# Segment sums scattered with an add onto the nodes' product rows, in a graph network of four blocks

## The edit

The scatter in the loop of sums and the one in the closing now add onto `d_y`, which gets the spare rows. `t_agg`, its clearing, the closing's gather and addition, and the load of `t_agg` go. The totals stage loads `d_y` alone, 8 steps ahead, and copies it into the tile with the column of ones; ScalarE's copy back into `held` goes. The rows of messages and sums are 96 wide instead of 97.

```diff
-    d_y = dram("d_y", [N, D])
+    d_y = dram("d_y", [N + SPARE, D])
-    t_agg = dram("t_agg", [N + SPARE, AGG])
...
+                sp.dma_start(d_y[N:N + SPARE, :].rearrange("(p t) d -> p (t d)", p=P), zero[:, 0:SPARE // P * D])\
+                    .then_inc(s_z.sem, 16)
...
-                    table = t_agg.rearrange("(p t) d -> p (t d)", t=(N + SPARE) // P)
-                    w = 2 * CLEAR * AGG
-                    for c in range(8):
-                        pool.dma_start(table[:, c * w:(c + 1) * w].rearrange("p (a w) -> p a w", a=2),
-                                       blank[:, :, :]).then_inc(s_clear.sem, 16)
-                        for t in range(c * ET // 8, (c + 1) * ET // 8):
...
+                    for t in range(ET):
...
     def aggregate_phase(name, held, gram, lo, hi):
...
-                    if t.after(4):
-                        sp.wait_ge(s_cp.sem, s_cp.at(t.s - 3))
-                        sp.nop(nofuse=True)
-                        sp.wait_ge(s_st.sem, s_st.at(t.s - 3))
-                        sp.nop(nofuse=True)
-                    in_two(sp, held[:, bass.ds(t.s * K, K), :], rows(d_y, t.s), s_y[t.c % 4])
-                    in_two(sp, c[:, t.c % 4], rows(t_agg, t.s), s_c[t.c % 4])
+                    if t.after(8):
+                        sp.wait_ge(s_h.sem, s_h.at(t.s - 7))
+                        sp.nop(nofuse=True)
+                    in_two(sp, held[:, bass.ds(t.s * K, K), :], rows(d_y, t.s), s_y[t.c % 8])
...
-                    dve.memset(c[:, t.c % 4, :, D], 1.0)
-                    dve.tensor_tensor(c[:, t.c % 4, :, 0:D], c[:, t.c % 4, :, 0:D], held[:, bass.ds(t.s * K, K), :],
-                                      ALU.add).then_inc(s_h.sem, 1)
+                    if t.after(4):
+                        dve.wait_ge(s_st.sem, s_st.at(t.s - 3))
+                    dve.tensor_copy(c[:, t.c % 4, :, 0:D], held[:, bass.ds(t.s * K, K), :]).then_inc(s_h.sem, 1)
...
     def scatter_step(pool, sums, sig, s):
...
-            pool.indirect_dma_start(out=t_agg, out_offset=GATHER(ap=out_idx[:, s * K + k:s * K + k + 1], axis=0),
-                                    in_=sums[:, k, :], in_offset=None).then_inc(sig.sem, 16)
+            pool.indirect_dma_start(out=d_y, out_offset=GATHER(ap=out_idx[:, s * K + k:s * K + k + 1], axis=0),
+                                    in_=sums[:, k, :], in_offset=None, compute_op=ALU.add).then_inc(sig.sem, 16)
...
     def close_segments(name, tail):
...
-                pool.indirect_dma_start(out=row[:, 0, :], out_offset=None, in_=t_agg,
-                                        in_offset=GATHER(ap=fix_idx[:, :], axis=0)).then_inc(s_g.sem, 16)
-                pool.wait_ge(s_dve.sem, s_dve.at(2))
+                pool.wait_ge(s_dve.sem, s_dve.at(1))
                 pool.nop(nofuse=True)
-                pool.indirect_dma_start(out=t_agg, out_offset=GATHER(ap=fix_idx[:, :], axis=0), in_=row[:, 1, :],
-                                        in_offset=None).then_inc(s_s.sem, 16)
+                pool.indirect_dma_start(out=d_y, out_offset=GATHER(ap=fix_idx[:, :], axis=0), in_=carry[:, :],
+                                        in_offset=None, compute_op=ALU.add).then_inc(s_s.sem, 16)
```

More of the change, by code:

```diff
@@ L43 @@
 WHOLE = P // 16 * 16
-CLEAR = (N + SPARE) // P // 16
 EP = ET + K
@@ L331, in places @@
             away, fin = sb("pl_away", [P, ET + 1]), sb("pl_fin", [P, ET + 1])
-            zero = sb("pl_zero", [P, (N + SPARE) // P])
+            zero = sb("pl_zero", [P, max((N + SPARE) // P, SPARE // P * D)])
             slot = sb("pl_slot", [P, 4])
@@ L345, in _ @@
                 sp.wait_ge(s_dve.sem, s_dve.at(1))
-                sp.dma_start(t_pos.rearrange("(p t) a -> p (t a)", p=P), zero[:, :]).then_inc(s_z.sem, 16)
-                sp.wait_ge(s_z.sem, s_z.at(16))
+                sp.dma_start(t_pos.rearrange("(p t) a -> p (t a)", p=P), zero[:, 0:(N + SPARE) // P]).then_inc(s_z.sem, 16)
+                sp.dma_start(d_y[N:N + SPARE, :].rearrange("(p t) d -> p (t d)", p=P), zero[:, 0:SPARE // P * D])\
+                    .then_inc(s_z.sem, 16)
+                sp.wait_ge(s_z.sem, s_z.at(32))
             @block.vector
@@ L401, in places @@
         s_dev.base += 1
-        s_z.base += 16
+        s_z.base += 32
     def gather_places(pool, sig, lo, hi):
@@ L625, in node_phase @@
             if kind == "first":
-                blank = sb("blank", [P, 2, CLEAR * AGG])
-                s_clear, s_placed = signal("cleared"), [signal(f"scatter_{b}") for b in range(2)]
+                s_placed = [signal(f"scatter_{b}") for b in range(2)]
             pT = ctx.enter_context(nc.psum_tensor(f"{name}_pT", [D, R_pT, 2, 512], F32))
@@ L670, in _ @@
                         dve.memset(zeros[:, :], 0.0)
-                    if kind == "first":
-                        dve.memset(blank[:, :, :], 0.0)
                     dve.memset(wide[:, :], 0.0).then_inc(s_set.sem, 1)
@@ L1000, in _ @@
                 def _(pool):
-                    table = t_agg.rearrange("(p t) d -> p (t d)", t=(N + SPARE) // P)
-                    w = 2 * CLEAR * AGG
-                    for c in range(8):
-                        pool.dma_start(table[:, c * w:(c + 1) * w].rearrange("p (a w) -> p a w", a=2),
-                                       blank[:, :, :]).then_inc(s_clear.sem, 16)
-                        for t in range(c * ET // 8, (c + 1) * ET // 8):
[L1008 to L1013, removed]
+                    for t in range(ET):
+                        sg = s_placed[t // K % 2]
+                        if t % K == 0 and t >= 2 * K:
+                            pool.wait_ge(sg.sem, sg.at(16 * K * (t // K // 2)))
+                        pool.indirect_dma_start(out=t_pos, out_offset=GATHER(ap=out_idx[:, t:t + 1], axis=0),
+                                                in_=place[:, t:t + 1], in_offset=None).then_inc(sg.sem, 16)
                     for b in range(2):
@@ L1085, in node_phase @@
         if kind == "first":
-            s_clear.base += 16 * 8
             for b in range(2):
@@ L1106, in aggregate_phase @@
             zeros = ctx.enter_context(nc.sbuf_tensor(f"{name}_zeros", [P, AGG], F32))
-            s_y = [signal(f"store_a{b}") for b in range(4)]
-            s_c = [signal(f"store_b{b}") for b in range(4)]
-            s_h, s_st, s_z, s_cp = signal("h_ready"), signal("summed"), signal("setup"), signal("pool_ready")
+            s_y = [signal(f"held_load_{r}") for r in range(8)]
+            s_h, s_st, s_z = signal("h_ready"), signal("summed"), signal("setup")
             s_pos = signal("placed")
@@ L1115, in load, with take @@
                 def load(t):
-                    if t.after(4):
-                        sp.wait_ge(s_cp.sem, s_cp.at(t.s - 3))
+                    if t.after(8):
+                        sp.wait_ge(s_h.sem, s_h.at(t.s - 7))
                         sp.nop(nofuse=True)
-                        sp.wait_ge(s_st.sem, s_st.at(t.s - 3))
-                        sp.nop(nofuse=True)
-                    in_two(sp, held[:, bass.ds(t.s * K, K), :], rows(d_y, t.s), s_y[t.c % 4])
-                    in_two(sp, c[:, t.c % 4], rows(t_agg, t.s), s_c[t.c % 4])
-                pipeline(sp, NSTEP, [(0, load)], 4)
+                    in_two(sp, held[:, bass.ds(t.s * K, K), :], rows(d_y, t.s), s_y[t.c % 8])
+                pipeline(sp, NSTEP, [(0, load)], 8)
             @block.vector
             def _(dve):
[L1128 to L1132, removed]
-                    dve.memset(c[:, t.c % 4, :, D], 1.0)
-                    dve.tensor_tensor(c[:, t.c % 4, :, 0:D], c[:, t.c % 4, :, 0:D], held[:, bass.ds(t.s * K, K), :],
-                                      ALU.add).then_inc(s_h.sem, 1)
-                pipeline(dve, NSTEP, [(0, add)], 4)
+                dve.memset(zeros[:, :], 0.0)
+                dve.memset(c[:, :, :, :], 1.0).then_inc(s_z.sem, 1)
+                dve.wait_ge(s_z.sem, s_z.at(1))
+                def take(t):
+                    dve.wait_ge(s_y[t.c % 8].sem, s_y[t.c % 8].at(32 * (t.turn(8) + 1)))
+                    if t.after(4):
+                        dve.wait_ge(s_st.sem, s_st.at(t.s - 3))
+                    dve.tensor_copy(c[:, t.c % 4, :, 0:D], held[:, bass.ds(t.s * K, K), :]).then_inc(s_h.sem, 1)
+                pipeline(dve, NSTEP, [(0, take)], 8)
             @block.gpsimd
@@ L1141, in _ @@
                 gather_places(pool, s_pos, lo, hi)
[L1143 to L1149, removed]
             @block.tensor
@@ L1161, in _ @@
                 gram_edge(pe, gram, zeros, False)
-        for sg in s_y, s_c:
-            for r, x in enumerate(sg):
-                x.base += 32 * len(range(r, NSTEP, 4))
+        for r, x in enumerate(s_y):
+            x.base += 32 * len(range(r, NSTEP, 8))
         s_z.base += 1
-        for x in (s_h, s_st, s_cp):
+        for x in (s_h, s_st):
             x.base += NSTEP
@@ L1201, in close_segments @@
         with ExitStack() as ctx:
[L1202 to L1205, removed]
```

(22 more changed lines are left out.)

## The computation

```python
h = (x @ W).reshape(N, H, D)
e = leaky_relu((h . a_src)[src] + (h . a_dst)[dst])
alpha = softmax of e over the edges (and the own loop) of each dst
out = segment_sum(h[src] * alpha, dst).mean(over heads) + b
x = relu(batch_norm(out over all nodes)) + x
```

## Baseline

| what | value |
|---|---|
| median of 3 runs | 6827.59 us |
| the profiled execution's own time | 6836.47 us |
| its span in the profile | 6834.4 us |
| busy POOL / DVE / PE / ACT | 4513.3 / 3635.0 / 3182.2 / 2096.3 us |
| HBM read / written | 510.97 / 423.04 MB |

### Profiler output for the unedited kernel

One profiled execution on the slowest core, in us unless ns is written; L12 is line 12 of the kernel. 1 busy time (PEld: TensorE's weight loads), 2 busy tenths in 40 slices (PEclk: granted clock), 3 DMA queues, 4 the chain that ended last, 5 costly groups with the idle time before them and its releaser, 6 DMA issues. The chain is left out here.

```text
span 6834.4 us, 70049 instructions
## 1 busy us (share of the span) xinstructions
PE 3182.2 (47%) x15168; PEld 2606.2 (38%) x15168; DVE 3635.0 (53%) x9838; ACT 2096.3 (31%) x4702; POOL 4513.3 (66%) x3287
## 2 busy tenths in 40 slices
PE   3643334755644446546632444046656665724300
PEld 3531112345622223345522334035655665624300
DVE  4420006635500046439956766896555877666654
ACT  3532222211111112125534555064223554501000
POOL 5747774777877737766668882355846841378687
PEclk7555556767755557665555555555556787856555
DMA  7941110167722211478879995154545876867732
GB/s 156 214 121 36 35 35 18 33 173 192 230 51 51 51 27 34 97 174 219 219 175 222 244 242 148 23 143 121 139 112 155 246 226 199 257 144 193 177 78 67
DMA packets 803366, 936.74 MB, mean 137 GB/s; under 512 B 506807, under 2 KB 592256, under 8 KB 801527
## 3 DMA queue, kind: packets, MB, share of 16 engines
q1 hardware_dynamic: 609616, 754.95, 42.3%
q0 software_dynamic: 193536, 179.63, 12.2%
HBM read 510.97 MB, written 423.04 MB: 137 GB/s over the span
## 5 line engine op out<-in xcount | busy, mean ns | idle before, releaser
L1184 POOL DMA_INDIRECT t_agg<-edges_sums,out_idx x400 | 476.1, 1190 | 292.7 <-DVE edges_sums L1484 171.4
L1376 DVE TENSOR_TENSOR edges_zr<-edges_xs,edges_xd 125x768 f32<-125x768 f32 x50 | 47.9, 958 | 1148.6 <-DMA edges_xd<-t_h,dst_idx 551.9
L1643 POOL DMA_INDIRECT totals<-t_c,now_idx x400 | 516.0, 1290 | 191.7 <-issue 121.3
L1566 PE MATMUL edges_pY<-edges_w,edges_zc 96*125 96x384 f32 x800 | 404.9, 676 | 214.8 <-DVE edges_msg L1505 176.7
L1395 PE MATMUL edges_pT<-ident,edges_zr 125*96 125x125 f32 x400 | 94.2, 416 | 621.9 <-DVE edges_es L1380 621.9
L1566 PEld LDWEIGHTS edges_pY<-edges_w,edges_zc 96*125 96x125 f32 x800 | 202.6, 262 | 414.9 <-DVE edges_msg L1505 215.7
L2263 POOL DMA_INDIRECT out_dram<-out_x,fin_idx x201 | 272.5, 1356 | 98.1 <-issue 97.5
L1505 DVE SCALAR_TENSOR_TENSOR edges_msg<-edges_pY,edges_al,edges_msg 125x96 f32<-125x96 f32 x1200 | 296.2, 309 | 76.2 <-ACT edges_msg L1550 75.2
L2083 POOL DMA_INDIRECT edges_x<-t_v,now_idx x200 | 294.0, 1470 | 58.1 <-issue 57.8
L1395 PEld LDWEIGHTS edges_pT<-ident,edges_zr 125*96 125x96 f32 x400 | 73.1, 194 | 666.4 <-issue 563.8
L407 POOL DMA_INDIRECT place<-t_pos,src_idx x200 | 264.8, 1324 | 93.1 <-issue 86.5
(11 more groups left out here) (515 smaller groups left out, 11217.8 us busy)
## 6 DMA issues: line engine op xcount, KB each, us to landing
t_g<-third_out SPq DMA_DIRECT2D x50, 700.0 KB
agg_c<-t_agg SPq DMA_DIRECT2D x100, 339.5 KB
held<-d_y SPq DMA_DIRECT2D x100, 336.0 KB
fourth_in<-t_g SPq DMA_DIRECT2D x100, 336.0 KB
t_agg<-first_blank POOLq DMA_DIRECT2D x8, 2462.9 KB, 19.1
t_h<-first_h SPq DMA_DIRECT2D x50, 364.0 KB
t_x<-second_h SPq DMA_DIRECT2D x50, 364.0 KB
e_rx<-own_xd SPq DMA_DIRECT2D x26, 672.0 KB
```

The source lines that it names most:

```text
L1184: pool.indirect_dma_start(out=t_agg, out_offset=GATHER(ap=out_idx[:, s * K + k:s * K + k + 1], axis=0), in_=sums[:, k, :], in_offset=None) ...
L1566: last = pe.matmul(pY[:, k, 0:H * D], zc[:, t.b, g, (k % HALF) * P:(k % HALF + 1) * P], w[:, :], start=True, stop=True)
L1643: pool.indirect_dma_start(out=rows_[:, t, :], out_offset=None, in_=table, in_offset=GATHER(ap=now_idx[:, t:t + 1], axis=0)).then_inc(s_g[r ...
```

## Timing with the edit

New time over old: 1.0319, so slower.

The changed kernel takes 7046.64 us, the median of 4 runs (7045.19 to 7055.4), against 6832.53 us for the kernel before beside it. The ratio is 1.0319, with a 95% interval from 1.0302 to 1.0335: slower by 214 us, where 98 us less had been forecast. The profiled execution has a span of 7044.6 us, 210.2 us more than before.

A forecast was written before the change was run, and what follows sets the result against it. The prediction took POOL to pace the loops of sums and limit the totals stages, and DMA to nearly fill the first stage. 6827.6 - 65 - 44 - 8 + 20 gave about 6730 us, range 6670 to 6920.

The forecast's parts named there:

- nearly the same issue, plus 0.05 us: Two loops of sums: each of 400 adding scatters issues 0.05 us longer than a plain one, plus 20 us in all.
- the multiplier, 40 us for each 0.1 us: Two loops of sums: each 0.1 us of longer issue per scatter costs 40 us over 400 scatters.
- some 117 us of gain forecast elsewhere: Outside the loops of sums: minus 65 us in the first stage, 44 in the totals stages, 8 in the closings.
- Its case for the other side: Loops of sums: reading before each write costs POOL or its queue 0.5 us a scatter, 200 us, ending near 6910; slower 0.28.
- What paces the loops: Two loops of sums: POOL sets the pace, 400 scatters at 1.187 us with 0.30 us of issue between, 298 us a loop.
- the sums are ready before POOL wants them: Loops of sums: sums are ready some 3 us before POOL wants them, so a slightly later landing costs nothing.
- The first stage: Start of the kernel, DMA nearly full: without 19.7 MB of clearing it ends near 360 us instead of 425, minus 65 us.
- POOL's scatters of positions until about 337 us: First stage: POOL still issues 200 scatters of positions at 1.49 us, 298 us, from 39 to about 337 us.
- 50 steps of the node pipeline at 5.85 us: Near the first stage's end: the node pipeline runs each of its 50 steps in 5.85 us, 293 us in all.
- no longer short of data: Near the first stage's end: the node pipeline no longer lacks data and runs a step in 5.85 us.
- The totals stages: Two stages with half the loads: POOL's 100 place gathers stay the limit, 150 us for 173, minus 44 us together.
- The closings: Two closings after the loops: each loses a gather and an add, 4 us each, minus 8 us.

## Afterwards

### Why the prediction was wrong

The kernel became slower because POOL sets the pace of the two loops that scatter the sums, and an indirect scatter that adds holds POOL for 1.98 us where a plain one holds it for 1.19 us. There are 400 of them, and between them POOL waits for nothing but 0.30 us of issue, so the two loops grew from 597 to 918 us, by 320 us. With the add alone taken out of the changed kernel the time fell from 7046.6 to 6721.4 us; with the add alone put into the kernel before it rose from 6831.0 to 7146.5 us.

- **The step that failed** was "nearly the same issue, plus 0.05 us" for an adding scatter, a term of plus 20 us. It came to 0.79 us and plus 320 us. The traces before had no adding scatter, and the prediction said so, yet it gave the likeliest case next to nothing for it. It also had the multiplier, 40 us for each 0.1 us. The break-even could have been read: with some 117 us of gain forecast elsewhere, 0.29 us a scatter eats all of it, a quarter more on an instruction of 1.19 us. Its case for the other side, 0.5 us more a scatter and 6910 us, put the cost in the right place, POOL's time for each scatter, and made it too small; the upper end of the range, 6920 us, lies just above it. That case gave the read of the old row as the reason. The runs show that the add makes the instruction longer; which part of its work does so stays open.
- **What paces the loops was right.** Once a loop runs, POOL waits only for its own issue, before and after. That the sums are ready before POOL wants them also held, with more room: about 3 us ahead before and 9 us after (the step at 1286 us has its sums at 1277 us). VectorE waited 125 us in both loops for scatters to land before, and 403 us after, which is the longer pace seen from the other side and costs nothing by itself. VectorE's waits for the scatters, in us and times, before and then after:

```profile
  DVE edges_sums L1484: 124.5, 46
```

```profile
  DVE edges_sums L1454: 402.9, 46
```

- **The first stage was right in kind and mis-sized, minus 65 us for minus 89 us.** Its DMA was nearly full, 20 MB of clearing went, and the first edge gather, which follows the stage, started at 342 instead of 431 us. The prediction put the stage's end at 360 us, though its own two terms, POOL's scatters of positions until about 337 us and 50 steps of the node pipeline at 5.85 us, 293 us in all, leave less. In fact both ended within a few us of each other: the last of those scatters starts at 332.7 us, and the steps took 5.60 us (the pipeline's copies of `first_out` start between 56.6 and 330.8 us). Nor was the pipeline "no longer short of data": the DMA share was still 1.00 and 0.92 between 130 and 330 us, and VectorE waited 70 us for its loads, for 177 us before. With the clearing put back alone, the first edge gather started at 429.6 us again, and the time was 70 us longer.
- **The totals stages were right in what limits them and too high in gain, minus 44 us for minus 24 us.** The loads fell by half and the products of the first of the two were done by about 1590 us, but POOL's 100 gathers of places went on alone until 1663 us. The prediction gave them the pace of a quiet stretch, 1.49 us, from start to end. They took 1.63 us (1663 less 1499.6 us, over 100), though most that ran alone took 1.51 us. Beside the loads single gathers still held POOL for up to 1.52 us instead of 1.21. And two pauses stayed, which the quiet pace leaves out: in the first totals stage POOL idles 6.4 and 6.7 us ahead of its 40th and its 79th gather in the kernel before, and 7.6 and 2.2 us ahead of the same two in the kernel after. The profile shows no wait for them.
- **The closings**, the two steps after the loops that add what a segment brought over, gave 2.3 us, not 8. In the first, the time up to the scatter fell only from 8.2 to 5.7 us with the gather and the addition gone. The scatter left there is an adding one, at 1.98 us for 1.22 us, and the time behind it until POOL's next gather grew from 3.2 to 3.9 us. Before, then after:

```profile
L1226 POOL DMA_INDIRECT t_agg<-edges_close_row,fix_idx x2: 1216/1217/1218, 1422.8 to 2843.5; - x2
```

```profile
L1198 POOL DMA_INDIRECT d_y<-edges_close_before,fix_idx x2: 1982/1983/1984, 1493.6 to 3069.0; - x2
```

The gains together were 115 us against 117 us forecast, the two edge stages' 5 us of loss aside. That they agree is luck: the first stage gave 24 us more than forecast, the totals stages and closings 26 us less. The term for the adding scatter decided the outcome. The Trainium skill bears on it, though not with a price: its page "DMA: Bandwidth & Descriptors", section "SWDGE vs HWDGE vs iDMA", says that for a transfer issued from GpSimd software on its cores builds the descriptors, and that adding during a transfer is to be had only there. The trace agrees with the first part as far as it can: the longer time lies on POOL's own instruction, 1.98 us also in the closing, where POOL has waited for all earlier scatters to land. No run here adds from another engine, so the second part is not shown.

### What to carry to other kernels

An adding scatter saves a table, its clearing and its reading, but the engine that issues it pays: here 0.79 us more for each scatter of 125 rows, about two thirds on top of the plain one. Before scattering with an add, see whether that engine has idle time between its scatters; where it paces the loop, multiply the extra time by the number of scatters and set it against what the table costs, which here was 320 us against 115 us. By these numbers the table can go for a gain where the issuing engine waits for others. Fewer and larger scatters may also help, since with 25 rows in place of 125 an adding scatter still took 0.53 us more than a plain one; larger ones were not tried.

### What the runs showed of the hardware that had not been expected

An adding scatter is cut into far more packets. The traffic of the issuing queue in the first loop, before (1130 to 1400 us, 182 scatters) and after (1050 to 1480 us, 188 scatters), as packets, MB, and the time they took as a share of 16 engines:

```profile
q0 software_dynamic: 11521, 8.94, 15.7%
```

```profile
q0 software_dynamic: 78120, 9.42, 30.2%
```

That is 63 packets a scatter before and 416 after, for the same rows: 3.3 a row instead of 0.5. It goes with the add: 64 with the add alone taken out of the changed kernel, 416 with the add alone put into the kernel before. The time in which the transfers kept the DMA engines busy grew from 42 us (15.7% of 270 us) to 130 us (30.2% of 430 us), and still lies far from full, so the DMA engines are not what the loop waits for. POOL's longer time does not simply follow the packets: with 25 rows a scatter they were 32 plain and 95 adding, 63 more for 0.53 us more, and with 125 rows 353 more for 0.79 us more. What POOL spends it on was not settled.

POOL's time for a plain scatter is also the same for narrow rows and for wide ones. The scatters of positions in the first stage, 125 rows of 4 bytes, take the 1187 ns that those of 384 bytes take:

```profile
L1003 POOL DMA_INDIRECT t_pos<-place,out_idx x200: 1182/1187/1361, 35.7 to 332.7; - x100
```

Whether the same holds for adding scatters is not shown: they were run with rows of 96 and 97 only.

POOL's indirect gathers elsewhere also differ a little from program to program: those of the edge stages took 1199 ns before and 1209 ns after. It was 1209 ns in the kernel with the plain scatter too, and 1198 ns once the clearing was put back, so it goes with the clearing part of the program and not with the add. An edge stage, from its first gather to its first scatter, is 2 to 4 us longer or shorter with it. The cause was not looked for.
